# Attention loop: scores ahead of the turned x, scale moved to the score copy, one place search moved

### What is the reference?

```python
def attention(x, ctx):            # x: (4, 1024, 256), ctx: (4, 77, 256)
    q = heads(layernorm(x) @ Wq); k = heads(ctx @ Wk); v = heads(ctx @ Wv)
    scores = q @ k.T / sqrt(16)   # 16 heads of 16; masked, and causal (triu) over 77 keys
    return unheads(softmax(scores) @ v) @ Wo
x = x + tanh(g_xattn) * attention(x, ctx)
xf = layernorm(x).reshape(4096, 256)
vals, idx = top_k((xf @ Wr.T).T, 128)                 # per expert
w = softmax(vals)
h = gelu(einsum('ecd,esdm->ecsm', xf[idx], W1) + b1)  # 4 slices of 256 hidden
y = (einsum('ecsm,esmk->ecsk', h, W2) + b2).reshape(48, 128, 256) * w
x = x + tanh(g_ffn) * scatter_add(zeros, idx, y)
```

### Which lines change?

Three things are reordered in the attention loop. TensorE makes the scores of tile k-2 ahead of turning x of tile k-1, and ScalarE copies the scores out ahead of xT (step 2 had this order before, too). The scale by rstd goes from the exponential to the copy of the scores, and the wait for it too. VectorE's last place search of the step before goes from ahead of the top reduction to behind the first match-replace.

```diff
--- before.py
+++ after.py
@@ -768,8 +768,6 @@
                 if k == DLAG:
                     place_blocks(3, NCH, 9)
                     assert prep[0] == V_BLOCKS
-                if picking and q:
-                    places_of(q - 1, (q - 1) % LT, RS - 1)
                 if there(k, SLAG):
                     tops(k - SLAG)
                 if k == SLAG:
@@ -780,6 +778,8 @@
                         statistics(g)
                 if picking:
                     take_out(q, at, 0)
+                    if q:
+                        places_of(q - 1, (q - 1) % LT, RS - 1)
                     most_of(q, at, 1)
                     places_of(q, at, 0)
                     take_out(q, at, 1)
@@ -1015,16 +1015,15 @@
                     act.wait_ge(s["pt_ps"], 3 * t + g + 1)
                     act.activation(probT[0:CH, v, q0:q1, :], bank[g % 2][0:CH, 0:P * (q1 - q0)]
                                    .rearrange("p (q t) -> p q t", t=P), ACT.Copy).then_inc(s["pt_sb"], 1)
-                if there(k, TLAG) and k > SLAG:
-                    turn_out(k - TLAG, (u + TLAG) % 2, "xT_ps", xt_ps, xT, "xT_sb")
                 if there(k, SLAG):
                     t, v = k - SLAG, (u + SLAG) % 2
                     act.wait_ge(s["s_ps"], t + 1)
                     if t >= 2:
                         act.wait_ge(s["pt_ps"], 3 * (t - 1))
-                    act.activation(prob[:, v, :].rearrange("p (c g x) -> p g c x", c=KC, g=RG), score_out, ACT.Copy
-                                   ).then_inc(s["s_out"], 1)
-                if k == SLAG:
+                    act.wait_ge(s["rstd1"], t // SETS + 1)
+                    act.activation(prob[:, v, :].rearrange("p (c g x) -> p g c x", c=KC, g=RG), score_out, ACT.Copy,
+                                   scale=ln1[3][:, t, 0:1]).then_inc(s["s_out"], 1)
+                if there(k, TLAG) and k > TLAG:
                     turn_out(k - TLAG, (u + TLAG) % 2, "xT_ps", xt_ps, xT, "xT_sb")
                 if k == SLAG:
                     place_params()
@@ -1063,8 +1062,7 @@
                 if there(k, SLAG):
                     t, v = k - SLAG, (u + SLAG) % 2
                     act.wait_ge(s["p_sub"], t + 1)
-                    act.wait_ge(s["rstd1"], t // SETS + 1)
-                    act.activation(prob[:, v, :], prob[:, v, :], ACT.Exp, scale=ln1[3][:, t, 0:1]).then_inc(s["p_exp"], 1)
+                    act.activation(prob[:, v, :], prob[:, v, :], ACT.Exp).then_inc(s["p_exp"], 1)
             for k in range(NT + GLAG):
                 step(k, k % 2)
 
@@ -1256,11 +1254,6 @@
                 mm.then_inc(s["pv_ps"], 1)
 
             def step(k, u):
-                if there(k, TLAG) and k > SLAG:
-                    pe.wait_ge(s["q_sb"], k - TLAG)
-                    if there(k, GLAG + 1):
-                        pe.wait_ge(s["x2T_sb"], k - GLAG)
-                    turn_x(k - TLAG)
                 if there(k, SLAG):
 
                     t, v = k - SLAG, (u + SLAG) % 2
@@ -1283,8 +1276,11 @@
                                 "p (h k) -> p h k", h=1).broadcast_to([P, KC * HR, NK]), start=False, stop=True,
                                 skip_group_check=True)
                     mm.then_inc(s["s_ps"], 1)
+                if there(k, TLAG) and k > TLAG:
+                    if there(k, GLAG + 1):
+                        pe.wait_ge(s["x2T_sb"], k - GLAG)
+                    turn_x(k - TLAG)
                 if k == SLAG:
-                    turn_x(k - TLAG)
                     pe.wait_ge(s["v_prep"], V_VALUES)
                     turn_params()
                     values_of(2, B)
```

### What did one profiled run look like?

How to read it: one execution, slowest core, us unless ns; L and a number is a source line. 1 busy time by engine, 2 the same in 40 slices (tenths; PEclk the granted TensorE clock), 3 DMA queues, 4 the chain that set the end, 5 groups by cost and what they waited for, 6 DMA issues and landing times. The chain is left out here.

```text
span 613.3 us, 14033 instructions
## 1 busy us (share of the span) xinstructions
PE 540.2 (88%) x4854; PEld 488.2 (80%) x4854; DVE 349.7 (57%) x1223; ACT 304.8 (50%) x750; POOL 321.0 (52%) x445
## 2 busy tenths in 40 slices
PE   7899999999999999983007999999999999999980
PEld 6788888888888888762007999999999999999970
DVE  4676499999999999978993122222222222222220
ACT  1567777777777777741001434344444444343430
POOL 5366445554444444432114777666656656666532
PEclk9999999999999999975556999999999999999995
DMA  7994002000200020002902378999898988989951
GB/s 230 359 362 143 19 19 88 18 30 10 90 20 23 19 90 19 22 17 79 351 10 69 100 206 242 263 250 247 245 255 229 255 254 227 251 237 263 246 117 23
DMA packets 80971, 91.98 MB, mean 150 GB/s; under 512 B 8933, under 2 KB 54406, under 8 KB 80902
## 3 DMA queue, kind: packets, MB, share of 16 engines
q1 hardware_dynamic: 68511, 77.27, 38.3%
q0 software_dynamic: 10944, 12.64, 12.7%
q10 hardware_dynamic: 1447, 1.18, 0.8%
HBM read 75.21 MB, written 15.86 MB: 148 GB/s over the span
## 5 line engine op out<-in xcount | busy, mean ns | idle before, releaser
L1091 ACT ACTIVATE probT<-score_ps,b1T 128x128 f32<-128x128 f32 x384 | 109.8, 368 | 159.3 <-PE score_ps L1375 159.3
L1375 PE MATMUL score_ps<-xT,w 128*128 128x128 f32 x1024 | 131.0, 281 | 0.5 <-DVE xT L933 0.5
L1375 PEld LDWEIGHTS score_ps<-xT,w 128*128 128x128 f32 x1024 | 125.9, 197 | 0.7 <-DVE xT L933 0.7
L536 POOL DMA_INDIRECT out_dram<-x,meta x48 | 77.2, 1609 | 70.5 <-DVE x L952 43.5
L463 POOL TENSOR_TENSOR prob<-top,prob 128x1232 f32<-128x1232 f32 x32 | 72.0, 2249 | 40.4 <-DVE top L687 40.4
L952 DVE TENSOR_SCALAR x<-bank,meta 128x256 f32<-128x256 f32 x48 | 23.2, 484 | 122.6 <-DMA out_dram<-x,meta 81.5
L1253 PEld LDWEIGHTS score_ps<-proj,probT 124*128 124x128 f32 (+1 forms) x640 | 76.1, 191 | 5.8 <-ACT probT L1016 5.8
L1253 PE MATMUL score_ps<-proj,probT 124*128 124x34 f32 (+2 forms) x640 | 79.7, 273 | 0.2
L942 DVE TENSOR_SCALAR o_sb<-bank,b2T 128x128 f32<-128x128 f32 x96 | 29.2, 346 | 72.5 <-PE bank L1388 72.3
L441 POOL TENSOR_SCALAR ln_var<-ln_mv 128x1 f32<-128x1 f32 (+1 forms) x40 | 8.9, 223 | 91.1 <-DVE ln_mv L718 83.3
L515 POOL DMA_INDIRECT meta<-table,slot_of x48 | 45.6, 951 | 14.6 <-issue 14.3
(11 more groups left out here) (195 smaller groups left out, 913.2 us busy)
## 6 DMA issues: line engine op xcount, KB each, us to landing
w<-in_L_ffn_W_dram SPq DMA_DIRECT2D x160, 256.0 KB, 4.9
xall<-in_L_ffn_W_dram SPq DMA_DIRECT2D x60, 256.0 KB, 4.8
proj<-in_L_ffn_W_dram SPq DMA_DIRECT2D x20, 256.0 KB, 4.5
normed<-x SPq DMA_DIRECT2D x32, 128.0 KB, 1.7
out_dram<-xall SPq DMA_DIRECT2D x8, 512.0 KB, 3.6
xall<-in_x_dram SPq DMA_DIRECT2D x6, 512.0 KB, 9.6
xall<-in_x_dram SPq DMA_DIRECT2D x4, 256.0 KB, 8.7
table<-prob ACTq DMA_DIRECT2D x2, 384.0 KB, 4.9
```

Of the source, the lines that this page charges most:

```text
L536: pool.indirect_dma_start(out_rows, bass.IndirectOffsetOnAxis(ap=meta[:, e, 0:1].bitcast(U32), axis=0), yo[:, e % 2, :], None, compute_op= ...
L1091: act.activation(hT[:, e % 2, m, :], h_psum[e % 2][:, m, :], ACT.Gelu, bias=b1T[:].rearrange("p n c -> p (n c)")[:, NM * e + m:NM * e + m + 1]
L1375: mm = pe.matmul(h_psum[e % 2][:, m, :], w1[e % W][:, sl, k, c::2], xgT[:, e % 2, k, :], start=(k == 0), stop=(k == KC - 1))
```

### How fast was the old version?

| | |
|---|---|
| median of 3 runs | 611.34 us (609.89 to 615.04) |
| profiled execution | 615.04 us, span 613.3 us |
| busy PE, PEld, DVE, ACT, POOL | 540.2, 488.2, 349.7, 304.8, 321.0 us |
| attention loop, merge, experts | to about 265 us, to about 322 us, to the end |

### What did the forecast say?

It took TensorE, with ScalarE's operands just in time, to bound unfolded attention steps and VectorE folding ones; 4.2 us plus 2.3 us made 6.5 us on 611.3, so 617.8 us, between 609 and 625.

### What happened to the run time?

The kernel now needs 0.58% more time.

The changed kernel takes 615.68 us (median of 20 runs, 610.93 to 619.69) against 611.15 us before (20 runs, 608.6 to 615.66): a ratio of 1.0058, with a 95% interval of 1.0036 to 1.0080. It is slower: the medians are 4.5 us apart, the ratio makes it 3.5 us (2.2 to 4.9), and the text goes by the ratio. The profiled execution took 617.08 us, its span is 615.3 us.

The account below looks back on a forecast made before the run.

Parts of the forecast that it names:

- The query starts 0.3 us late in every step that TensorE bounds.: Attention loop, TensorE: query projection waits for xT, copied behind the scores on ScalarE; 4.2 us over about 14 steps.
- The moved scale.: ScalarE's score copy, now scaled by the reciprocal deviation, ends at 150.1 or a little later; no size of its own.
- In some 15 folding steps part hides behind VectorE; 0.15 us each, 2.3 us.: Steps that also fold lists, where VectorE sets the period: the query's delay is partly hidden, costing 2.3 us in all.
- the rival: VectorE's match-replace gap filled, 0.15 us less in some 23 picking steps, query delay absorbed: 608 us; no chance of its own.
- the stall: TensorE's query projection held up by the xT copy behind the score copy on ScalarE: 0.3 us late.
- I expect nothing from the earlier tops.: Top reduction starts about 0.4 us earlier, but the exponential stands behind ScalarE's logit copy, subtraction already done: no gain.

### Why was the prediction right in direction, and where its sum was wrong?

The forecast was 617.8 us (609 to 625), slower by 6.5 us; measured are 615.68 us, 3.5 us slower by the ratio of 1.0058 (1.0036 to 1.0080). The direction came true, with a little over half of the size: the likeliest outcome was named as slower by over 1% (0.53), and the measured one lies within 1%, which had 0.35. The main cause is the one that it named: with the scores ahead of xT in ScalarE's order, the query projection waits on TensorE for the copy of xT. With that order put back in the changed kernel, 29 steps of the loop took 221.93 us instead of 226.84, 4.9 us less, and the kernel's ratio to before went from 1.0058 to 0.9988 (0.9956 to 1.0020).

In what follows the loop is read in two parts: 15 steps in which VectorE folds hardly any lists (unfolded), where TensorE sets the time, and 14 steps behind them, nearly all with folding.

- **"The query starts 0.3 us late in every step that TensorE bounds."** The mechanism was right. The unfolded steps went from 7.47 to 7.75 us, 4.0 us over 15 steps; the forecast was 4.2 over 14. That the sizes are so close is in part luck, as two terms that were left out nearly cancel. With the order alone the query came 0.29 us later behind the output projection, but the step became only 0.19 us longer (7.66): 0.10 came back, as the value matmuls no longer waited for probT, the copy of the turned probabilities (their weight loads had waited 5.8 us for it in all, and 0.3 after). And the longer score copy added 0.09 (steps of 7.56 us with the scale alone). Together they make the 0.28.
- **The moved scale.** The prediction let the score copy be "a little later with its scale" and gave that no term of its own. It has one: a scale by a per-partition column made the copy 1.29 us instead of 1.20, and the exponential without it 1.23 instead of 1.32. The second doesn't pay for the first. The score copy waits for the scores, which end at a time that TensorE sets, so what is saved ahead of that wait is lost in it, and what is added behind it comes out at the step's end. With the scale alone moved the kernel was slower, 1.0042 (1.0013 to 1.0072), and with the order new as well the 0.09 came on top (7.75 us against 7.66). The Trainium skill, in "ScalarE: Activation LUTs", section "What ACT_TABLE_LOAD costs", has each per-partition pointer operand at about 93 ns more for an ACTIVATE. The trace agrees: 1291 against 1201 ns, 90 ns.
- **"In some 15 folding steps part hides behind VectorE; 0.15 us each, 2.3 us."** The sum failed here. The 14 folding steps took 109.52 us instead of 109.73, a gain of 0.2 and no loss of 2.3. What was missing is the other part of the change. The place search between the match-replace and the dependent maximum, alone, took the 14 steps to 107.13 us, 2.6 less, 0.19 a step. The prediction had seen that gap, at 0.15 us a step, but kept it for the rival case instead of setting it into the sum. The term for the stall itself was near: with place search and scale moved, the new order took these steps from 107.33 to 109.52 us, 2.2 more, 0.16 a step. How much of the stall VectorE hides hangs on the place search, though. With the scale left alone, the order cost 0.93 us in these steps without the moved place search and 1.68 with it (107.13 to 108.81). So the two parts aren't independent: of the place search's 2.6 us the new order leaves 1.85 (110.66 to 108.81).
- **The rival: the gap filled in 23 picking steps (those in which VectorE picks the best logits) and the stall absorbed, 608 us.** Its first half was true for the folding steps only. In the unfolded picking steps the moved place search changed nothing (113.35 us with it and without), since TensorE sets them. Its second half, that the stall is absorbed, was wrong.
- **"I expect nothing from the earlier tops."** Right in its outcome: with the place search moved alone the tops come earlier in all picking steps, and the unfolded ones stayed at 7.47 us; in the folding ones VectorE, which sets them, had no wait that they could shorten. The reason given, that the subtraction is already done when the exponential's turn comes, holds in part: on the page before the exponential waited 6.6 us for GpSimd, in 13 of the 32 steps; with the place search alone 3.6 us, in 3 steps.

With the missing term the sum would have been 4.2 for the unfolded steps and about 0.15 lost and 0.15 to 0.19 won in each folding step, some 4 us in all. The loop shows 226.84 less 223.08, 3.8 us, and the whole kernel 3.5.

The single pair of profiles shows a span only 2.0 us longer (615.3 against 613.3). That pair alone would have misled: the time from the last exponential of the loop to the last logit copy was 22.0 us in one profile of the unchanged kernel and 18.9 in another. In the first TensorE's granted clock was 0.50 from 264 to 268 us, in the second 1.00. What makes it fall at one place in one execution and at another in the next wasn't tried.

### What carries over to other kernels?

In a pipelined loop where two engines hand operands to each other, look at the slack of each handover before swapping two copies: here the short copy (0.38 us), which starts other work, did better ahead of the long one (1.20 us). Work moved from one instruction to another on the same engine isn't neutral when a wait stands between them: here the 0.1 us saved ahead of the wait was worth nothing, and the 0.09 added behind it counted in full. And when a loop has stretches bound by different engines, put each part of a change into the sum of each stretch with its sign, rather than keeping the gains for the rival, and remember that a gain on one engine can uncover a loss that it had hidden.

### What did the runs show of the hardware?

- A VectorE maximum that waits by semaphore for the match-replace right in front of it starts 0.51 us after it; with an independent search between them the neighbours start 0.33 to 0.39 apart, and a maximum behind a search 0.34. Counted over the two places that the change touches (0.73 and 0.51 us before, 0.34 and 0.73 after), this order saves 0.17 us, and the 14 folding steps became 0.19 us shorter in the mean. The Trainium skill, in "VectorE: DVE Perf Modes", section "The DRAIN you can't avoid", measured a chain of eight copies that took the same time with a semaphore after each as with one at the end. For this pair the trace differs from it: a maximum that waits for the neighbour in front starts about 0.17 us later than one behind a search. Whether the semaphore or the data passed on is what costs it, no run here tells apart.
- The loop's step times repeat from one execution to the next (29 steps took 223.08 and 223.15 us in two profiles of one kernel), while the drain behind it varied by 3.1 us (22.03 and 18.92 us). In the one TensorE's granted clock was 0.50, the lower of its two levels (1.2 of 2.4 GHz), from 264 to 268 us, and in the other 1.00, though TensorE had been busy for 3.39 of the 4 us ahead of that in both. Small changes of a loop are better read from its steps in one trace than from the kernel's time.
